# Last graph layer: rows that arrive and leave in two halves, a fourth looked-up tile, and network sums on 32-row groups

**Profile.** One profiled execution on the slowest core, in us unless ns is written; L12 is line 12 of the kernel. 1 busy time (PEld: TensorE's weight loads), 2 busy tenths in 40 slices (PEclk: granted clock), 3 DMA queues, 4 the chain that ended last, 5 costly groups with the idle time before them and its releaser, 6 DMA issues. The chain is left out here.

```text
span 3724.0 us, 51387 instructions
## 1 busy us (share of the span) xinstructions
PE 2802.4 (75%) x14642; PEld 2216.6 (60%) x14642; DVE 2756.3 (74%) x5590; ACT 983.3 (26%) x1768; POOL 2487.6 (67%) x2607
## 2 busy tenths in 40 slices
PE   5448988888889704888888786888657878878883
PEld 5426666666666603777777675444326666666762
DVE  8677877778787719888877876888725677776764
ACT  0012322222323203665655552000001112111210
POOL 0387777777777457777777773555426777777774
PEclk8568889888888756999989888999858989889986
DMA  3020100101010013111110001333201121211110
GB/s 107 10 95 8 22 8 8 22 8 22 8 22 8 4 29 101 21 21 19 21 20 18 18 18 46 107 109 108 92 2 36 31 44 27 47 45 30 46 28 23
DMA packets 149957, 135.58 MB, mean 36 GB/s; under 512 B 66113, under 2 KB 131947, under 8 KB 146722
## 3 DMA queue, kind: packets, MB, share of 16 engines
q1 hardware_dynamic: 73378, 108.51, 9.5%
q0 software_dynamic: 76544, 26.67, 6.0%
HBM read 104.99 MB, written 30.02 MB: 36 GB/s over the span
## 5 line engine op out<-in xcount | busy, mean ns | idle before, releaser
L604 POOL DMA_INDIRECT gat<-table,istage x2050 | 2064.1, 1007 | 661.8 <-issue 580.3
L1680 PE MATMUL p_ends<-onehot,stat_m 128*112 128x448 bf16 x4000 | 1031.6, 425 | 178.7 <-DVEq L1444 134.7
L1680 PEld LDWEIGHTS p_ends<-onehot,stat_m 128*112 128x112 bf16 (+1 forms) x4000 | 944.1, 305 | 251.2 <-issue 174.8
L994 DVE TENSOR_SCALAR onehot<-iota_lo,lstage 128x448 bf16<-128x448 f16 x1200 | 416.0, 360 | 35.0 <-PE p_ends L1680 35.0
L773 ACT ACTIVATE hid<-p_pair,b1c 128x512 f32<-128x512 f32 x200 | 137.6, 688 | 677.3 <-PE p_pair L1929 677.3
L604 POOL DMA_INDIRECT gat<-table2f,istage x200 | 204.6, 1023 | 157.8 <-ACT wide L839 102.5
L1803 PE MATMUL p_pair<-stat_m,tabs 112*112 112x512 f16 x800 | 198.3, 392 | 63.4 <-DVE stat_m L1347 63.4
L1995 PE MATMUL p_ends<-stat_m,tabs 112*112 112x384 f16 x400 | 108.9, 435 | 152.6 <-DVE stat_m L1347 152.6
L1949 PE MATMUL p_pair<-w2t,hid 128*128 128x256 f32 x800 | 220.6, 426 | 1.6 <-DVEq L1594 1.6
L725 ACT ACTIVATE ea<-iota_lo,lstage 128x448 f16<-128x448 f16 x200 | 122.1, 658 | 373.5 <-PE p_ends L1680 306.9
L1929 PE MATMUL p_pair<-xt,w1z 128*128 128x256 f32 x800 | 207.4, 382 | 0.5 <-ACT xt L769 0.5
(11 more groups left out here) (295 smaller groups left out, 4683.7 us busy)
## 6 DMA issues: line engine op xcount, KB each, us to landing
onehot<-digits_t SPq DMA_DIRECT2D x100, 336.0 KB, 3.8
gat<-table,istage POOLq DMA_INDIRECT x2050, 2.3
running<-wide SPq DMA_DIRECT2D x15, 1280.0 KB, 4.7
stat_m<-starts SPq DMA_DIRECT2D x10, 1600.0 KB, 6.4
packed<-digits_t SPq DMA_DIRECT2D x50, 224.0 KB, 4.0
onehot<-digits_t SPq DMA_DIRECT2D x50, 168.0 KB, 4.0
starts<-wide SPq DMA_DIRECT2D x1, 8000.0 KB, 23.5
ea<-in_edge_attr_dram SPq DMA_DIRECT2D x50, 125.0 KB
```

The source lines that it names most:

```text
L604: pool.indirect_dma_start(row(s, t, d), None, table, bass.IndirectOffsetOnAxis(istage[:, s, d, t:t + 1], 0)).then_inc(s_gat[n][s], 16)
L994: row = v.tensor_scalar(onehot_row(4, g, 0, k), iota_lo[0:EP, :], lstage[:, s, 0, t:t + 1], None, ALU.is_equal)
L1680: last = te.matmul(acc, masks[:, s, q, :, g * og + k], onehot_row(ring, g, d, k), start=False, stop=False, skip_group_check=True)
```

**Timings so far.**

- median of three timed runs: 3725.97 us (3722.82 to 3730.21)
- profiled execution, its own time: 3725.79 us
- its span in the trace: 3724.0 us
- TensorE (PE) busy: 2802.4 us, 75%
- VectorE (DVE) busy: 2756.3 us, 74%
- GpSimd (POOL) busy: 2487.6 us, 67%
- ScalarE (ACT) busy: 983.3 us, 26%
- indirect gathers from the tables (L604), the groups that the page lists: 2050 and 200

**Task.**

```python
h = maximum(layernorm(x), 0)
hid = relu(edge_attr @ W1 + b1)                  # 100000 x 128
weights = (hid @ W2 + b2).reshape(-1, 16, 16)
src_rows = h[src]                                # one row of 16 per edge
messages = einsum('ei,eio->eo', src_rows, weights)
out = segment_sum(messages, dst) + h @ root
x = x + out
```

**Modification.** The number of looked-up tiles per chunk goes from 3 to 4, so GpSimd gathers 12. They come in two parts with semaphores of their own: first the 8 tiles of steps 0 to 3, then the 4 tiles of steps 4 to 7, where the looked-up tiles lie as well. VectorE builds the next chunk's columns before it waits for rows, frees the first part after step 4 and the second at the end, and adds the root term in two halves. TensorE's hidden sums read 32 rows of the weights and of `xt` each instead of 128 padded ones, two of them interleaved on different row groups; the pick stands after two of the four sums. The folded rows move to the bank of the turned attributes, so TensorE waits for their copy (`put_in3`) before it turns the next ones.

```diff
-PT = {1: 4, 2: 12, 3: 3}
+PT = {1: 4, 2: 12, 3: 4}
+FIRST3 = [t for t in range(CT - PT[3]) if t % HALF < HALF // 2]
+SECOND3 = [t for t in range(CT - PT[3]) if t % HALF >= HALF // 2]
...
-        p_folded3 = p_pick[0:EP, PT[3] * EP:PT[3] * EP + PT[3] * 2 * C]
+        p_folded3 = p_xt[0:EP, 2 * EP:2 * EP + PT[3] * 2 * C]
...
-                    pool.wait_ge(s_gfree[n], c + 1)
+                    pool.wait_ge(parts[0][2], c + 1)
                     pool.sem_inc(s_pool, 1)
                     pool.wait_ge(s_stage, c + (before + 1))
                     pool.sem_inc(s_pool, 1)
-                    for t in range(tiles):
...
+                    left = tiles
+                    for k, (those, landed, free) in enumerate(parts):
+                        if k:
+                            pool.wait_ge(free, c + 1)
+                            pool.sem_inc(s_pool, 1)
+                        for t in those:
+                            if left == min(AHEAD, tiles - 2) and at_next is not None:
+                                if pairs_read is not None:
+                                    for other, arrived, _ in parts:
+                                        pool.wait_ge(arrived[1 - s], pairs_read * (len(other) * len(ends_of) * 16))
+                                        pool.sem_inc(s_pool, 1)
+                                stage_indices(1 - s, at_next)
+                            gather(s, t, landed)
+                            left -= 1
...
-                gather_chunks(3, table3, (0,), lambda s, t, d: gat[:, s, t, 0:2 * C], CT - PT[3])
+                gather_chunks(3, table3, (0,), lambda s, t, d: gat[:, s, t, 0:2 * C], CT - PT[3],
+                              ((FIRST3, s_gat[3], s_gfree[3]), (SECOND3, s_gat_b, s_gfree_b)))
...
                     act.wait_ge(s_folded[3], chunk + 3)
-                    act.wait_ge(s_gfree[3], chunk + 1)
+                    act.wait_ge(s_gfree_b, chunk + 1)
...
-                    dve.wait_ge(s_gat[3][s], (i + 1) * ((CT - PT[3]) * 16))
-                    dve.wait_ge(s_put_in[3], chunk + 2)
+                    def add_roots(part):
+                        these = slice(part * HALF // 2, (part + 1) * HALF // 2)
+                        to, summed, rooted_rows = (t.rearrange("p (u j) c -> p u j c", u=2)[:, :, these, :] for t in
+                                                   (wide[:, at, :], m[:, :, 0, :], gat[:, s, :, C:2 * C]))
+                        return v.tensor_tensor(to, summed, rooted_rows, ALU.add)
+                    if more:
+                        columns(3, i_next, 1 - s, chunk + 1, range(B))
+                    dve.wait_ge(s_gat[3][s], (i + 1) * (len(FIRST3) * 16))
                     multiply(0)
                     for j in range(1, HALF):
+                        if j == HALF // 2:
+                            dve.wait_ge(s_gat_b[s], (i + 1) * (len(SECOND3) * 16))
+                            dve.wait_ge(s_put_in[3], chunk + 2)
                         multiply(j)
-                        c.wait(back=min(j, 2))
+                        c.wait(back=1 if j == HALF // 2 + 1 else min(j, 2))
+                        if j == HALF // 2 + 1:
+                            add_roots(0).then_inc(s_gfree[3], 1)
                         add_up(j - 1)
-                        if more and j == 1:
-                            columns(3, i_next, 1 - s, chunk + 1, range(B))
...
-                    c.link(v.tensor_tensor(wide[:, at, :], m[:, :, 0, :], gat[:, s, :, C:2 * C], ALU.add))
-                    dve.sem_inc(s_gfree[3], 1)
+                    c.link(add_roots(1))
+                    dve.sem_inc(s_gfree_b, 1)
...
-            def hidden_sums(jj):
+            def hidden_sums(*jjs):
                 for k in range(2):
-                    last = te.matmul(p_hid[jj % 2][:, k * 2 * EP:(k + 1) * 2 * EP], w1z_3[:, 2 * jj + k, :],
-                                     xt[:, 0:2, :].rearrange("p u e -> p (u e)"), start=True, stop=True)
-                last.then_inc(s_hp[3], 1)
+                    for jj in jjs:
+                        rows = slice(32 * jj, 32 * jj + 32)
+                        last = te.matmul(p_hid[jj % 2][:, k * 2 * EP:(k + 1) * 2 * EP], w1z_3[rows, 2 * jj + k, :],
+                                         xt[rows, 0:2, :].rearrange("p u e -> p (u e)"), start=True, stop=True,
+                                         tile_position=(32 * jj, 0))
+                        if k == 1:
+                            last.then_inc(s_hp[3], 1)
...
                 def chunk3(chunk, i_next, s_next):
+                    for j in range(2):
+                        weights3(chunk, j, 4)
+                    pe.wait_ge(s_put_in[3], chunk + 2)
                     turn_attributes(i_next, s_next)
-                    for jj in range(4):
-                        weights3(chunk, 2 * jj, 4)
-                        weights3(chunk, 2 * jj + 1, 4)
-                        if jj == 0:
-                            pe.wait_ge(s_xts[3], chunk + 2)
-                        pe.wait_ge(s_hs[3], chunk * 4 + 4 + jj - 1)
-                        hidden_sums(jj)
-                        if jj == 1:
-                            pick3(s_next, chunk + 1)
+                    for j in range(2, 4):
+                        weights3(chunk, j, 4)
+                    pe.wait_ge(s_xts[3], chunk + 2)
+                    pe.wait_ge(s_hs[3], chunk * 4 + 4)
+                    hidden_sums(0, 1)
+                    pick3(s_next, chunk + 1)
+                    for j in range(4, HALF):
+                        weights3(chunk, j, 4)
+                    pe.wait_ge(s_hs[3], chunk * 4 + 6)
+                    hidden_sums(2, 3)
                     fold3(s_next, chunk + 1)
```

More of the change, by code:

```diff
@@ L48 @@
 RING = {1: 2, 2: 3, 3: 1}
+FIRST3 = [t for t in range(CT - PT[3]) if t % HALF < HALF // 2]
+SECOND3 = [t for t in range(CT - PT[3]) if t % HALF >= HALF // 2]
+assert all(t % HALF >= HALF // 2 for t in range(CT - PT[3], CT))
 DT = TILES // 8
@@ L279, in gnn_program @@
         s_gfree = [sem(f"s_gfree{n}") for n in L]
+        s_gat_b = [sem(f"s_gat_b{s}") for s in range(2)]
+        s_gfree_b = sem("s_gfree_b")
         s_chain = [sem(f"s_chain{n}") for n in L]
@@ L595, in stage_indices, with gather_chunks, gather @@
                 pool.tensor_copy(istage[:, s, :, :], ends[:, :, at]).then_inc(s_stage, 1)
-            def gather_chunks(n, table, ends_of, row, tiles=CT):
+            def gather_chunks(n, table, ends_of, row, tiles=CT, parts=None):
+                parts = parts or ((range(tiles), s_gat[n], s_gfree[n]),)
                 before = n * CHUNKS
-                one = tiles * len(ends_of) * 16
-                def gather(s, t):
+                def gather(s, t, landed):
                     for d in ends_of:
@@ L605, in gather, with chunk @@
                                                 bass.IndirectOffsetOnAxis(istage[:, s, d, t:t + 1], 0)
-                                                ).then_inc(s_gat[n][s], 16)
-                def chunk(s, c, at_next=None, landed=None):
-                    pool.wait_ge(s_gfree[n], c + 1)
+                                                ).then_inc(landed[s], 16)
+                def chunk(s, c, at_next=None, pairs_read=None):
+                    pool.wait_ge(parts[0][2], c + 1)
                     pool.sem_inc(s_pool, 1)
@@ L630, in gather_chunks @@
                 with pool.Fori(0, PAIRS - 1) as i:
-                    chunk(1, 2 * i + 1, bass.ds(i * (2 * CT) + 2 * CT, CT), (i + 1) * one)
-                    chunk(0, 2 * i + 2, bass.ds(i * (2 * CT) + 3 * CT, CT), (i + 1) * one)
+                    chunk(1, 2 * i + 1, bass.ds(i * (2 * CT) + 2 * CT, CT), i + 1)
+                    chunk(0, 2 * i + 2, bass.ds(i * (2 * CT) + 3 * CT, CT), i + 1)
                 chunk(1, CHUNKS - 1)
@@ L1558, in sorted_order @@
                 dve.sem_inc(s_gfree[3], 2)
+                dve.sem_inc(s_gfree_b, 2)
                 dve.sem_inc(s_mfree[3], 4)
@@ L1595, in add_up @@
                         c.mark(v.tensor_reduce(sums[:, j], weighted[j % 3], AX_X, ALU.add))
-                    dve.wait_ge(s_gat[3][s], (i + 1) * ((CT - PT[3]) * 16))
-                    dve.wait_ge(s_put_in[3], chunk + 2)
+                    at = bass.ds(i * (2 * CT) + s * CT, CT)
+                    def add_roots(part):
[6 more added lines that the diff above has]
+                    dve.wait_ge(s_gat[3][s], (i + 1) * (len(FIRST3) * 16))
                     multiply(0)
                     for j in range(1, HALF):
+                        if j == HALF // 2:
+                            dve.wait_ge(s_gat_b[s], (i + 1) * (len(SECOND3) * 16))
+                            dve.wait_ge(s_put_in[3], chunk + 2)
                         multiply(j)
-                        c.wait(back=min(j, 2))
+                        c.wait(back=1 if j == HALF // 2 + 1 else min(j, 2))
+                        if j == HALF // 2 + 1:
+                            add_roots(0).then_inc(s_gfree[3], 1)
```

(7 more changed lines are left out.)

**Outcome.** Faster: a run takes 2.5% less time than it did.

The changed kernel takes 3630.43 us (3627.63 to 3631.89) against 3724.39 us (3719.43 to 3730.21) before, a ratio of 0.9746 with a 95% interval of 0.9729 to 0.9763. The profiled executions have spans of 3625.9 and 3724.0 us.

The account below looks back on a forecast made before the run. The prediction took GpSimd's gathers to set the last layer's pace. From 3726 us it took 62 for gathers and 23 for waits, added 5 for signals and took 5 at the end: 3641; it predicted 3642 us, range 3626 to 3674 us.

Parts of the forecast that it names:

- The gathers set the pace, and the fourth tile's 62 us are all on the path.: Last layer, GpSimd: one gather fewer in each of 50 chunks, at 1.24 us each, saves 62 us.
- VectorE is not the limit: a chunk whose rows had landed took 12.3 us.: Last layer, VectorE: 12.3 us for a chunk with landed rows; elsewhere it waited for gathers, 90.6 us in all.
- The halves remove about 23 of the 32.7 us of waits.: GpSimd's waits for a free buffer: freeing the first half early removes about 23 of 32.7 us.
- The columns' new place and TensorE's sums are off the path.: TensorE: earlier columns remove much of its 142.9 us wait, 32-row sums may overlap; all off the path.
- 5 us lost to more waits and signals, 5 us gained at the end.: GpSimd's second wait and signals cost 5 us; half a chunk of products after the last gather saves about 5 us.
- TensorE may stay at its lower rate and become the limit at 3800 us.: TensorE at its lower rate for half of each chunk, some 18.5 us per chunk, about 3800 us; slower given 0.03.
- its two large terms: Last layer, GpSimd: 62 us from 50 fewer gathers and about 23 us from fewer waits for a free buffer.
- the first term: Last layer, GpSimd: 62 us saved by one gather fewer in each of 50 chunks.

**Why the prediction of the time held and its reading of the limit did not.**

**The main cause.** The kernel became 94 us faster (3724.39 to 3630.43 us) because GpSimd issues 12 gathers instead of 13 for each of 50 chunks, *and* because buffers come back early enough for it to go on issuing. The last layer's stage, from the third layer's last gather to its own last one, went from 985.9 to 894.9 us. Putting the thirteenth gather back lengthens it by 63.3 us. Freeing whole buffers instead of halves lengthens it by 21.1 us, and by 96.9 us (to 991.8 us, above that of before) when VectorE also builds the next chunk's columns late, after its second product, and TensorE's network sums are padded again.

- **"The gathers set the pace, and the fourth tile's 62 us are all on the path."** The size was right for the finished kernel (63.3 us). As a statement on the kernel before it was wrong, and this is the step that failed: with the fourth tile added alone (whole buffers, late columns, padded sums) the kernel took 3737.02 us, ratio 1.002 (1.001 to 1.003), though GpSimd issued 50 gathers fewer; its waits for a free buffer rose from 32.7 to 115.3 us. The kernel before had two limits that nearly coincided. In its timeline two chunks, from one of VectorE's first products at 3199.65 us to the one after next at 3232.93 us, took 33.3 us. GpSimd needs 26 gathers 1.25 us apart and two index copies for them, about 32.9 us. But one buffer's own turn was just as long: 14.6 us from VectorE's first product to its release, 1.0 us until GpSimd's next gather starts, 15.2 us to the start of the thirteenth, and 2.5 us until VectorE begins again.

```profile
3199.65 0.69 DVE L1588 TENSOR_TENSOR pr<-p_pair,gat 128x512 f32<-128x512 f32 x1 [6.16 <-DMA gat<-table,istage]
...
3207.30 0.69 DVE L1588 TENSOR_TENSOR ab<-p_pair,gat 128x512 f32<-128x512 f32 x1 [2.31 <-PE p_pair L1949]
...
3213.83 0.42 DVE L1614 TENSOR_TENSOR wide<-m,gat 128x256 f32 x1 [0.16 <-DVE m L1595]
...
3215.25 0.94 POOL L604 DMA_INDIRECT gat<-table,istage  x1 [0.71 <-issue]
...
3230.46 0.95 POOL L604 DMA_INDIRECT gat<-table,istage  x1 [0.30 <-issue]
...
3232.93 0.69 DVE L1588 TENSOR_TENSOR pr<-p_pair,gat 128x512 f32<-128x512 f32 x1 [4.13 <-DMA gat<-table,istage]
```

  One gather less takes 2.5 us from the first limit per two chunks, but only half of that from the second, since a buffer's turn holds one refill (13.85 us to the start of the twelfth gather instead of 15.2 us). With the fourth tile alone even this was lost, and the turn was 34.0 us: VectorE held the buffer for 15.0 us, 0.4 us longer, and began 4.2 us after the last gather's start instead of 2.5 us, 1.7 us later. The means over 19 chunks of this buffer in each trace, without those that follow a block scan, go the same way: 15.3 against 14.4 us, and 3.7 against 2.7 us. Why VectorE began later stays open. In that turn a load of digits for the columns was issued 0.5 us ahead of the last gather (3229.34 against 3229.86 us), and 2.7 us ahead of it in the kernel before (3227.79 against 3230.46 us); that this load delays the rows was not tested. Nor was TensorE's new order of work, which came with the fourth tile, run by itself; what of the loss is the tile's and what the order's is not shown.
- **"VectorE is not the limit: a chunk whose rows had landed took 12.3 us."** That was the favourable one of two kinds of chunk, which mostly alternate. The other, which follows a wait for rows, ran 14.6 us from first product to the end of its root sum (3199.65 to 3214.25). VectorE builds the next chunk's columns inside it, TensorE's pick stands behind those columns, and VectorE waited 2.31 us for the bank that TensorE makes after the pick, at a granted clock of 0.50 (3202 to 3208 us) and in 3.25 us against 1.89 us in the next chunk of the same kernel. The forecast looked at busy time per chunk, and not at how long a buffer is held.
- **"The halves remove about 23 of the 32.7 us of waits."** With the halves, early columns and 32-row sums but 13 gathers the stage was 27.7 us shorter than before and held no such wait: a little more than was forecast, though for the three parts together. With halves, VectorE begins after 8 gathers of a chunk instead of all of them, and GpSimd refills those 8 while VectorE works on the other 4.
- **"The columns' new place and TensorE's sums are off the path."** This holds in the changed kernel: with both put back it took 3630.57 us, so the fourth tile and the halves carry the whole gain between them. It fails when whole buffers are kept: moving the columns ahead of the wait for rows took the kernel from 3737.02 to 3660.32 us with padded sums, and from 3725.7 to 3657.25 us with 32-row sums, while the sums alone moved it by 11 us at most. Halves and early columns are two remedies for the same hold, and either takes away most of the waits: of 96.9 us of stage the early columns alone give back 79.0 us and the halves alone 96.4 us.
- **"5 us lost to more waits and signals, 5 us gained at the end."** A chunk in the changed kernel takes 15.25 us, which twelve gathers 1.25 us apart and the index copy fill, so the extra waits cost nothing that can be seen. The end became 4.0 us shorter.
- **"TensorE may stay at its lower rate and become the limit at 3800 us."** It did not. From 3203 to 3215 us the changed kernel's granted clock was 1.00, that is 2.4 GHz. The danger was real in the other order: with the fourth tile alone TensorE stood idle 5.2 us ahead of the pick, the granted clock from 3203 to 3207 us was 0.50, which is 1.2 GHz, and the pick took 3.66 us against 1.93 us in the next chunk. The Trainium skill ("TensorE: Matmul & The Clock Gate", Part 1) says that a gate sets the array's clock by how busy the engine has lately been and that the idle rate is 1.2 GHz; the trace agrees, with 0.50 after the idle stretch.

The forecast of 3642 us (its terms add up to 3641) was close because its two large terms, 62 and 23 us, measured 63.3 and 27.7 us when all parts of the change stood together. That they did was in part luck, since the forecast did not see that the first term depends on the second or on the early columns: by its own terms the fourth tile alone would have taken 3662 us, 75 us too low.

**What to carry to other kernels.**

When a producer with two buffers looks like the limit, add up one buffer's whole turn as well: hold, release, refill, landing. Where that comes to twice the producer's time per buffer, cutting the producer's work alone gains at most half as much, since one refill lies in the turn and two in the producer's time for both buffers; a slightly longer hold or landing takes that back, as here, where it gained nothing. Take work for the next chunk out of the stretch in which a buffer is held, or free the buffer in parts; here either did most of it, and together they gained less than the sum.

**What the runs showed of the hardware.**

- Two of the network's sums on 32 rows each are shorter than two padded ones, but by less than their matmuls show. Two padded sums take 1.72 us from one weight load to the next operation's (3210.17 to 3211.89 us with the fourth tile alone), and two on different row groups 1.06 us (3215.18 to 3216.25 us in the changed kernel); but TensorE's weight loads stand idle 0.33 us ahead of them (95 such gaps in 730 us, 31.5 us in all):

```profile
3215.18 0.73 PEld L1961 LDWEIGHTS p_pair<-xt,w1z 32*128 32x128 f32 x8 [0.33 <-issue]
3216.25 0.97 PEld L2037 LDWEIGHTS p_xt<-fold_z,prod 112*128 112x128 f32 x8 [0.33 <-DVE prod L1588]
```

  The next load, of full height, has the same gap here, which is already inside the 1.06 us. Together 1.39 us instead of 1.72 us. The Trainium skill ("TensorEngine Tiling (Array Packing)", Key Properties) says that tiles work in parallel and that changing the tiling mode drains the engine. The trace fits both, with the shorter time and the 0.33 us on either side; that the gap is such a drain was not tried.
- An indirect gather of 128 rows costs GpSimd the same whether 12 or 13 follow one another: 0.95 us and a gap of 0.30 us in both kernels.
